# Key-value products as 64 x 64 diagonal blocks, and a search whose rounds share their second count

### Which function is being tuned?

```
q = relu(h Wq)/4 ; k = relu(h Wk)/4 ; v = h Wv ; u = silu(h Wu)      # 16 heads of 16 features
kv  = sum over tokens of k^T v, per head                              # 16 x 16 a head
out = (q kv) / rms over the head * u ;  h = h + out Wo
acts = mean over tokens of gelu(layernorm(h) patterns^T)              # 2048 an image
top 256 of 2048 -> process layer (1024) -> top 128 -> 128 values -> output layer (2048) -> top 256
h = h + one row of 256 per image
```

### What was edited?

In `kv_prod` each matmul of 128 x 128 becomes two of 64 x 64, of the two blocks on the diagonal; the first writes partitions 0 to 63 of the bank, the second partitions 64 to 127, in turn. `mask_kv` becomes two operations, one for each 64 partitions, which write only the diagonal blocks of `kv`; GpSimd clears `kv` once at the start, and the first `mask_kv` waits for that.

In a round of the search VectorE counts the first threshold over 1024 columns as before and the second over the first 640; ScalarE counts the third over 1024 and the second over the last 384. Both engines write float32r into one tile `numbers` (`count`, `signs`, and a constant `offset`). TensorE makes count + offset - signs/2 and the sum over the two partitions in one accumulation of three float32r matmuls with weights `image_sum` and `image_minus_half`; two PSUM banks are used in turn. ScalarE's small operation goes. All rounds are written out on all engines, with constant slices. Three short ScalarE operations set up the new weights and `numbers`.

```
 kv_prod:
+    for u in range(2):
+        cols = slice(m * P + u * HALF_P, m * P + (u + 1) * HALF_P)
+        last = pe.matmul(gb[1][half_p(u), at:at + HALF_P], k[:, img, t, cols],
+                         v[:, img, t, cols], start=t == 0, stop=t == 1)
 mask_kv:
+    for u in range(2):
+        last = dve.tensor_tensor(kv[half_p(u)].rearrange("p i m d -> p (i m) d")[:, :, half_p(u)],
+                                 gb[1][half_p(u), 0:n * HALF_P].rearrange("p (n d) -> p n d", n=n),
+                                 w.head_mask[half_p(u), half_p(u)]....to_broadcast([HALF_P, n, HALF_P]), ALU.mult)
 gpsimd:
+    pool.memset(kv[:], 0.0).then_inc(kv_cleared, 1)
 sum_halves(n):
+    tally = tallies[n % 2][:, 0:4]
+    if n >= 2:
+        pe.wait_ge(judged, n - 1)
+    pe.matmul(tally, image_sum[:], offset, start=True, stop=False)
+    pe.wait_ge(counted_too, n + 1)
+    pe.matmul(tally, image_minus_half[:], signs, start=False, stop=False)
     pe.wait_ge(counted, n + 1)
-    pe.wait_ge(counted_too, n + 1)
-    pe.matmul(sums[:, 0:3], same_image[:], count[:], start=True, stop=True).then_inc(summed, 1)
+    pe.matmul(tally, image_sum[:], count, start=False, stop=True).then_inc(summed, 1)
 count_too(n, search):
-    act.activation(reached_too[:], word[:], ACT.Sign, scale=-1.0, bias=tried[:, 4:5],
-                   accum_out=signs[:]).then_inc(signs_summed, 1)
-    act.wait_ge(signs_summed, n + 1)
-    act.activation(count[:, 2:3], signs[:], ACT.Identity, scale=-0.5,
-                   bias=half_width[:]).then_inc(counted_too, 1)
+    act.activation(reached_too[:, 0:HALF], word[:], ACT.Sign, scale=-1.0, bias=tried[:, 4:5],
+                   accum_out=signs[:, 2:3])
+    act.activation(reached_too[:, HALF:], word[:, SHARED_AT:], ACT.Sign, scale=-1.0,
+                   bias=tried[:, 3:4], accum_out=signs[:, 1:2]).then_inc(counted_too, 1)
 scalar, ahead of the rounds:
+    act.activation(image_sum[:], same_image[:], ACT.Copy)
+    act.activation(image_minus_half[:], same_image[:], ACT.Copy, scale=-0.5)
+    act.activation(numbers[:], blank[:], ACT.Copy).then_inc(numbers_made, 1)
 try_three(search, r):
+    for m, cols in enumerate((HALF, SHARED_AT)):                     # 1024, 640
+        last = dve.tensor_scalar(reached[m][:, 0:cols], word[:, 0:cols], tried[:, 1 + m:2 + m],
+                                 0.0, ALU.is_ge, ALU.add, accum_out=count[:, m:m + 1])
...
-    with dve.Fori(0, ROUNDS // UNROLL) as i:
-        for m in range(UNROLL):
-            try_three(search, i * UNROLL + m)
+    for r in range(ROUNDS):
+        try_three(search, r)
```

More of the change, by code:

```diff
@@ L235, in flat, with half_p @@
             return ap.rearrange("p t d -> p (t d)")
+        HALF_P = P // 2
+        def half_p(u):
+            return slice(u * HALF_P, (u + 1) * HALF_P)
         block = ctx.enter_context(nc.Block())
@@ L445, in kv_prod @@
                     for m in range(s.halves):
-                        at = (img * s.halves + m) * P
+                        at = (img * s.halves + m) * HALF_P
                         for t in range(2):
-                            last = pe.matmul(gb[1][:, at:at + P], k[:, img, t, m * P:(m + 1) * P],
-                                             v[:, img, t, m * P:(m + 1) * P], start=t == 0, stop=t == 1)
+                            for u in range(2):
+                                cols = slice(m * P + u * HALF_P, m * P + (u + 1) * HALF_P)
+                                last = pe.matmul(gb[1][half_p(u), at:at + HALF_P], k[:, img, t, cols],
+                                                 v[:, img, t, cols], start=t == 0, stop=t == 1)
                 last.then_inc(kv_done, 1)
@@ L935, in route @@
         ahead = sb("ahead", [P, 5])
-        count = sb("count", [P, 3])
-        signs = sb("signs", [P, 1])
-        half_width = sb("half_width", [P, 1])
+        blank = sb("blank", [P, 12])
+        numbers = sb("numbers", [P, 12], F32R)
+        count, signs, offset = (numbers[:, n:n + 4] for n in (0, 4, 8))
+        image_sum = sb("image_sum", [P, P], F32R)
+        image_minus_half = sb("image_minus_half", [P, P], F32R)
         passed = sb("passed", [P, 3])
@@ L946, in route @@
         sums = ctx.enter_context(nc.psum_tensor("sums", [P, 512], F32))
+        tallies = [sums, turn[2]]
         prod = [ctx.enter_context(nc.psum_tensor(f"rp{b}", [P, 512], F32)) for b in range(4)]
@@ L1019, in _ @@
                                pattern=[[-1, P]], channel_multiplier=1).then_inc(masks_made, 1)
-            pool.memset(half_width[:], HALF / 2).then_inc(masks_made, 1)
+            pool.memset(blank[:], 0.0).then_inc(masks_made, 1)
+            pool.wait_ge(masks_made, 5)
+            pool.memset(blank[:, 9:10], (HALF - SHARED_AT) / 2)
+            pool.memset(blank[:, 10:11], HALF / 2).then_inc(masks_made, 1)
             pool.memset(values[:, :, s.d_pv:], 1.0).then_inc(masks_made, 1)
@@ L1030, in _ @@
                     last.then_inc(acts_turned, 1)
-            pe.wait_ge(masks_made, 6)
+            pe.wait_ge(masks_made, 7)
             def turn_table(f):
@@ L1113, in _ @@
                 last.then_inc(output_product, 1)
-            with pe.Fori(0, STAGE // UNROLL) as i:
-                for n in range(UNROLL):
-                    sum_halves(STAGE + i * UNROLL + n)
+            for n in range(STAGE, 2 * STAGE):
+                sum_halves(n)
             place_ties(3)
@@ L1145, in count_too @@
                 act.wait_ge(tried_made, n + search + 1)
-                act.activation(reached_too[:], word[:], ACT.Sign, scale=-1.0, bias=tried[:, 4:5],
-                               accum_out=signs[:]).then_inc(signs_summed, 1)
-                act.wait_ge(signs_summed, n + 1)
-                act.activation(count[:, 2:3], signs[:], ACT.Identity, scale=-0.5,
-                               bias=half_width[:]).then_inc(counted_too, 1)
+                if n == 0:
+                    act.wait_ge(numbers_made, 1)
+                with nc.allow_low_precision(reason="whole numbers up to 1024"):
+                    act.activation(reached_too[:, 0:HALF], word[:], ACT.Sign, scale=-1.0, bias=tried[:, 4:5],
+                                   accum_out=signs[:, 2:3])
+                    act.activation(reached_too[:, HALF:], word[:, SHARED_AT:], ACT.Sign, scale=-1.0,
+                                   bias=tried[:, 3:4], accum_out=signs[:, 1:2]).then_inc(counted_too, 1)
             def copy_table(f):
@@ L1195, in _ @@
             for search in (2, 3):
-                with act.Fori(0, ROUNDS // UNROLL) as i:
-                    for n in range(UNROLL):
-                        count_too(search * ROUNDS + i * UNROLL + n, search)
+                for n in range(ROUNDS):
+                    count_too(search * ROUNDS + n, search)
             keep_chosen(2, 4)
@@ L1219, in try_three @@
                     n, at = search * ROUNDS + r, 6 * r
[L1220 to L1225, removed]
+                    if n == 0:
+                        dve.wait_ge(numbers_made, 1)
+                    with nc.allow_low_precision(reason="whole numbers up to 1024"):
+                        for m, cols in enumerate((HALF, SHARED_AT)):
+                            last = dve.tensor_scalar(reached[m][:, 0:cols], word[:, 0:cols], tried[:, 1 + m:2 + m],
+                                                     0.0, ALU.is_ge, ALU.add, accum_out=count[:, m:m + 1])
+                        last.then_inc(counted, 1)
+                    dve.tensor_scalar(ahead[:], steps[:, at + 6:at + 11], tried[:, 0:1], None,
+                                      ALU.add).then_inc(ahead_made, 1)
                     dve.wait_ge(summed, n + 1)
-                    dve.tensor_scalar(passed[:], sums[:, 0:3], float(s.k_in), 0.0, ALU.is_ge, ALU.add,
+                    dve.tensor_scalar(passed[:], tallies[n % 2][:, 0:3], float(s.k_in), 0.0, ALU.is_ge, ALU.add,
                                       accum_out=found[:]).then_inc(judged, 1)
@@ L1230, in try_three @@
                     dve.wait_ge(judged, n + 1)
-                    size = slice(at + 5, at + 6) if isinstance(at, int) else bass.ds(at + 5, 1)
-                    dve.scalar_tensor_tensor(tried[:], found[:].to_broadcast([P, 5]), steps[:, size], ahead[:],
-                                             ALU.mult, ALU.add).then_inc(tried_made, 1)
+                    dve.scalar_tensor_tensor(tried[:], found[:].to_broadcast([P, 5]), steps[:, at + 5:at + 6],
+                                             ahead[:], ALU.mult, ALU.add).then_inc(tried_made, 1)
                     dve.wait_ge(tried_made, n + search + 2)
-                with dve.Fori(0, ROUNDS // UNROLL) as i:
-                    for m in range(UNROLL):
-                        try_three(search, i * UNROLL + m)
+                for r in range(ROUNDS):
+                    try_three(search, r)
             def count_ties(src, kth, is_tie, number, k):
@@ L1355, in search_steps @@
     size = 4.0 ** np.arange(KEY_ROUNDS - 1, -1, -1)
```

(2 more changed lines are left out.)

19 lines of the change are left out of this document (11 added, 8 removed).

### What did one profiled run look like?

The page is one execution under the profiler, slowest core; times in us unless marked ns, Lnnn a source line. Parts: engine busy times, 40 slices in busy tenths (PEclk is TensorE's granted clock), DMA queues, the critical chain, the costliest instruction groups (busy, mean ns, idle before and its releaser), DMA issues. The chain is left out here.

```text
span 1686.6 us, 32100 instructions
## 1 busy us (share of the span) xinstructions
PE 1482.2 (88%) x9909; PEld 1437.1 (85%) x9909; DVE 1020.7 (61%) x2461; ACT 872.3 (52%) x3121; POOL 111.1 (7%) x240
## 2 busy tenths in 40 slices
PE   5899999999999999999999999999999998563211
PEld 5899999999999999999999999999999997441110
DVE  6765566666665655556555565556665542766676
ACT  4455555555555555555555555555555555541320
POOL 0000000000000000000000000000000000000000
PEclk9999999999999999999999999999999999556555
DMA  9211111111111111111111111111100001374007
GB/s 200 74 44 44 43 42 42 42 42 42 42 42 42 42 42 40 40 40 40 41 42 42 42 42 42 42 42 42 42 10 10 10 10 39 122 268 174 0 0 305
DMA packets 53092, 99.34 MB, mean 59 GB/s; under 512 B 16705, under 2 KB 35649, under 8 KB 52033
## 3 DMA queue, kind: packets, MB, share of 16 engines
q1 hardware_dynamic: 50768, 96.91, 19.7%
q10 hardware_dynamic: 2288, 2.00, 0.6%
HBM read 73.17 MB, written 25.69 MB: 59 GB/s over the span
## 5 line engine op out<-in xcount | busy, mean ns | idle before, releaser
L613 ACT ACTIVATE ffn<-ffn 128x196 f32<-128x196 f32 x1024 | 329.7, 322 | 236.8 <-PE ffn L504 236.3
L504 PE MATMUL ffn<-x_t_hi,pat_w_hi 128*128 128x392 f32 x1024 | 360.6, 352 | 1.7 <-DVE x_t_lo L772 1.7
L504 PE MATMUL ffn<-x_t_hi,pat_w_lo 128*128 128x392 f32 x1024 | 348.6, 340 | 0.0
L504 PE MATMUL ffn<-x_t_lo,pat_w_hi 128*128 128x392 f32 x1024 | 348.2, 340 | 0.0
L435 PE MATMUL gen<-qkvu_w_hi,h_t_hi 128*98 128x256 f32 x768 | 215.4, 280 | 1.4 <-ACT q_t L571 1.4
L435 PE MATMUL gen<-qkvu_w_hi,h_t_lo 128*98 128x256 f32 x768 | 215.0, 280 | 0.0
L435 PE MATMUL gen<-qkvu_w_lo,h_t_hi 128*98 128x256 f32 x768 | 214.7, 280 | 0.0
L504 PEld LDWEIGHTS ffn<-x_t_hi,pat_w_hi 128*128 128x128 f32 x1024 | 193.1, 189 | 2.0 <-DVE x_t_lo L772 2.0
L504 PEld LDWEIGHTS ffn<-x_t_lo,pat_w_hi 128*128 128x128 f32 x1024 | 194.3, 190 | 0.0
L613 ACT ACTIVATION_READ_ACCUMULATOR ffn<-ffn 128x1 f32 x1024 | 194.3, 190 | 0.0
L504 PEld LDWEIGHTS ffn<-x_t_hi,pat_w_lo 128*128 128x128 f32 x1024 | 192.9, 188 | 0.0
(11 more groups left out here) (190 smaller groups left out, 2750.3 us busy)
## 6 DMA issues: line engine op xcount, KB each, us to landing
raw<-in_x_dram SPq DMA_DIRECT2D x752, 56.0 KB, 2.0
h_dram<-h SPq DMA_DIRECT2D x128, 98.0 KB
process_nat<-ocess_input_weights_dram SPq DMA_DIRECT2D x8, 1024.0 KB, 4.8
process_t<-h_dram SPq DMA_DIRECT2D x8, 896.0 KB, 11.2
out_dram<-process_t SPq DMA_DIRECT2D x8, 896.0 KB, 6.7
h_early<-h_dram SPq DMA_DIRECT2D x4, 896.0 KB, 11.9
out_dram<-h_early SPq DMA_DIRECT2D x4, 896.0 KB, 4.0
pat_nat<-_ffn_input_patterns_dram SPq DMA_DIRECT2D x1, 2048.0 KB, 15.7
```

Of the source, the lines that this page charges most:

```text
L504: last = pe.matmul(fb[f % FFN_BANKS][:, 0:T2], a[:, d, f * P:(f + 1) * P], b[:, d, :], start=n == 0, stop=n == 3 * s.halves - 1)
L613: last = act.activation(cols, cols, ACT.Gelu, accum_out=gelu_sum[:, par, at:at + 1])
```

### What were the times without the change?

| | us |
|---|---|
| median of 3 runs (1689.15 to 1692.24) | 1691.65 |
| the profiled execution's own time | 1688.76 |
| its span, first to last instruction | 1686.6 |
| TensorE matmuls busy | 1482.2 (88%) |
| TensorE weight loads busy | 1437.1 (85%) |
| VectorE busy | 1020.7 (61%) |
| ScalarE busy | 872.3 (52%) |
| GpSimd busy | 111.1 (7%) |

### What did the forecast say?

TensorE was taken to bound the tower and a three-engine chain the searches. Gains of 19.5 and 26.2 us, 45.7 together, off the profiled 1688.8 gave 1643; with 2.9 for the median, 1646 us, range 1633 to 1666.

### Did it help?

New time over old: 0.9745, so faster.

The changed kernel takes 1647.40 us (median of 4, 1647.15 to 1649.54) against 1691.76 for the kernel before in the same runs: ratio 0.9745 [0.9733, 0.9758], 44.4 us less. The forecast was 1646. The profiled execution took 1649.54 (span 1647.8, before 1686.6).

What follows compares the result with a forecast made beforehand.

Steps and rivals of the forecast that it cites:

- 16 pairs of records: Key-value product block in the tower: two 64-column records take the time of one, 0.057 us a pair, 0.91 us.
- entry and exit: TensorE's change of width around each product block: 0.12 us entering, 0.15 leaving; bounds together 0.10 and 0.55.
- (a): Search rounds: VectorE's second count goes from 1024 to 640 columns, 0.40 us less a round, 12.8 us in all.
- (b): Search rounds: only one float32r pass remains behind VectorE, -0.21 us a round, 6.7 us in all; bounds -0.25 and 0.
- (c): Search rounds: constant slices remove the register step ahead of the candidates, -0.11 us a round, 3.5 us in all.
- (d): Searches: removing VectorE's loops saves about 0.2 + 0.4 + 0.2 us a search, 3.2 us in four.
- the covers named: Mask keeps 1.2 us ahead of the heads; ScalarE's count ends by 2.01 us into a round, VectorE's at 2.08.
- rival 1: Product blocks: halves overlap but weight loads aren't hidden, 7.7 us lost, 1673 us; chance 0.10 together with rival 4.
- rival 4: Product blocks: the halves don't overlap, 8.6 us lost in the tower, 1674 us; chance 0.10 together with rival 1.
- rival 3: Full drain at product blocks and a short gain in search rounds: tower gains 10.6, 1658 to 1665 us; chance 0.09.
- Rival 2: Product blocks: 32 records limited by issue at 0.086 us each, 39 us lost in the tower, 1705 us; chance 0.06.
- the full rule: Product blocks: changing tiling mode drains TensorE, so entry and exit together would take 0.55 us.

Runs made afterwards that it cites:

- e3: Changed kernel with all sixteen product records of the lower half first, then all of the upper, not in turn: 1668.86 us.
- e1: Kernel before with only the key-value products and their mask changed, searches as before: 1674.49 us, ratio 0.9911 to the kernel before.
- e2: Kernel before with only the searches changed, products and mask as before: 1663.61 us, ratio 0.9843 to the kernel before.
- e5: Changed kernel with VectorE counting all 1024 columns for the second threshold and no second Sign pass on ScalarE: 1659.43 us.
- e6: Changed kernel with VectorE's rounds as a loop of two turns of four rounds again, step sizes through a register: 1656.15 us.
- e7: Changed kernel with the second count cut at column 512 in place of 640, giving ScalarE a larger share: 1651.95 us.
- e4: Changed kernel with the three small sums of a round in float32 (two passes each) in place of float32r: 1659.16 us.
- e12: Changed kernel with float16 sums in place of float32r and the second count cut at column 512 in place of 640: 1635.99 us.
- e8: Changed kernel with the first image's products moved ahead of the ffn step before, making two blocks of 16 records a pair of images: 1658.35 us.
- e9b: Changed kernel with the heads product also cut into 64-row blocks, halves in turn into two PSUM banks, gates and readers waiting for both images: 1653.62 us.
- e10: Changed kernel with float16 in place of float32r for the small sums, the second count's cut kept at 640: 1641.20 us.
- e11: Changed kernel with float16 sums and the second count cut at column 544 in place of 640: 1639.59 us.

### Why was the prediction right?

| term | predicted | measured |
|---|---|---|
| 16 pairs of records | 0.91 | 0.93 (0.058 a pair) |
| entry and exit | 0.12 + 0.15 | 0.14 + 0.21 |
| a block, before 1.79 | 1.18 | 1.28 |
| products, whole tower | -19.5 | -15.5 (first block to last ffn) |
| (a) shorter second count, a round | -0.40 | -0.40 |
| (b) one pass from load to judging | -0.21 | -0.21 |
| (c) no register step | -0.11 | -0.11 |
| (d) loops, four searches | -3.2 | -3.7 (27.2 less 32 x 0.734) |
| searches | -26.2 | -27.2 |
| both | -45.7 | -42.7 |

Of the 3.7 in (d), 0.45 are two long rounds (4.17 and 3.92 us) in the last search of the profiled execution before.

The mechanism of each part was right: the halves pair (e3), the parts add up (e1, e2), (a) is VectorE's alone (e5), (c) and (d) were on the chain (e6), and the covers named held (mask 1.21 us ahead of the heads, ScalarE's share in time). Mis-sized was the step "I allow 0.12 us on entry and 0.15 us on leaving": it measured 0.35 together, since the second pair also comes late on entry (0.107 behind the first) and on leaving the first full-width record starts 0.10 late and holds the next for 0.286 us where the pitch is 0.178. That is 0.08 of the 0.10 us by which the block is longer; the pairs give the rest. Over 32 pairs of images it is some 3.3 us; the other 0.7 by which the tower fell short is lost in its first and last pairs, for each pair between gains 0.51. The tower's 15.5 lies inside the bounds of 10.6 to 25.

Term (b) was right as a number for the changed kernel, but its lower bound (0 if the signs' load is still under way) was nearer than the prediction took it: the slack is 0.08 us (the signs' load holds the queue for 0.17 from 1558.79, as e7 shows, and the count's comes at 1559.04). e4 and e7 show what lies behind it.

That the time came out within 1.4 us of the forecast is in part luck. The parts gave 42.7 us where the forecast had 45.7: the tower fell 4.0 short, the searches went 1.0 over. The medians differ by 44.4, with an interval of some 2 us to either side. (The lower end of the range, 1633, was wider than the prediction's own best bounds, 25 and 29.5, which make 1637.)

The profiled executions differ by only 38.8 us in span. The changed kernel's was late by 1.1 us at its first block, and its products of L1097 and L1136 ran longer by 1.1 and 1.7 with the code unchanged. The two rows below are L1136 in the changed kernel and, as L1137, in e12 (busy us, mean ns):

```profile
L1136 PE MATMUL rp<-output_t,small_t 128*64 128x512 f32 x8 | 3.7, 1075 | 0.3 <-ACT small_t L1219 0.3
```

```profile
L1137 PE MATMUL rp<-output_t,small_t 128*64 128x512 f32 x8 | 1.9, 605 | 0.3 <-ACT small_t L1220 0.3
```

The granted clock there is 0.51 in the changed kernel's execution, 1.00 in e12's and before. It does not come with the change each time: the step takes 1.9 us in e1 to e6 and in e8, as before, and 3.3 to 3.7 in e7, e9b, e10 and e11. What decides it these runs do not show. The other runs of the changed kernel are 2.1 to 2.4 us shorter than the profiled one; this clock as the reason would fit, but they have no trace.

The rivals: rival 1 (loads not hidden) and rival 4 (no overlap) fall by the starts of L455; rival 3 by both, though the tower's gain lies about midway between it and the forecast. Rival 2 (records limited by issue) falls: 32 records in 0.93 us are 0.029 each. The Trainium skill (TensorE: Matmul & The Clock Gate, "Wait — 56ns, not 53.3ns?") gives 62 ns a matmul where its microcode decodes, and a floor of some 25 ns from start to start in either case. The trace rules out the 62 here, and agrees with the 25 only in the mean: inside a pair the starts are 7 ns apart. The Trainium skill (TensorEngine Tiling (Array Packing), "Tiling Modes") says that a change of tiling mode drains TensorE. The trace agrees in part: the last record starts at 729.46 with a modelled end at 729.68, and the next ffn record starts at 729.61, ahead of that end. 0.35 us were paid, where the prediction put the full rule at 0.55.

### What carries over to other kernels?

Where only diagonal blocks of a product are wanted, 64-column tiles in turn halve its time, less a fixed price for each change of width (here 0.35 us): keep such records in one block, and look first whether the load of a tile's weights is covered by its moving columns (e9b suggests it). In a round across engines, share work until two engines finish together, but count what each puts into the next engine's queue: the earlier one's load can bind while its own result is in time. And before balancing, ask what the smallest exact type is for the small operands on the chain.

### What was not expected of the hardware?

- A weight load of 128 columns at the 1.2 GHz level (granted clock 0.50) holds TensorE's queue for 0.16 to 0.21 us in float32r and for 0.02 to 0.04 in float16 (starts of e7's and e12's loads). The Trainium skill (TensorE: Matmul & The Clock Gate, "Weight-path perf modes — Fast Weight Load (FWL) and DoubleRow") says that loads of 128 weight columns of a type other than FP32 are read by a faster path; e10 to e12 agree with that in direction, and the float32r loads here don't show that gain.
- When e3 passes from the lower to the upper half, three records of the upper half start among the lower half's last ones: a record of the other half starts early when it stands about four places behind in the stream (the seventeenth starts 5 ns after the thirteenth), not when it stands sixteen behind.
- Rows of 64 pair as columns of 64 do, two records 7 ns apart, but at 0.087 us a pair (e9b), where columns of 64 take 0.058; loads of 98 weight columns would explain the pace.
